# Softmax sums carried through TensorE in the first and the last attention layer of a four-layer graph network

### What does this kernel compute?

```python
# layer 0 (conv)
logits = jnp.einsum('ehd,ehd->eh', q[dst], k[src]) / jnp.sqrt(jnp.float32(D))
seg_max = jax.ops.segment_max(logits, dst, num_segments=n)
expv = jnp.exp(logits - seg_max[dst])
denom = jax.ops.segment_sum(expv, dst, num_segments=n)
attn = expv / denom[dst]
agg = jax.ops.segment_sum(attn[:, :, None] * v[src], dst, num_segments=n)
...
# layer 3 (last): attention and scan
e = jax.nn.leaky_relu(s_src[src] + s_tgt[tgt], 0.2)
exp_e = jnp.exp(e - jnp.max(e))
denom = jax.ops.segment_sum(exp_e, tgt, num_segments=n)
attn = exp_e / (denom[tgt] + 1e-16)
agg = jax.ops.segment_sum(proj[src] * attn[:, :, None], tgt, num_segments=n)
...
y = _mamba(x[perm], ...)   # h = dA_t * h + dBx_t, step by step over the nodes
```

### Which lines change?

Four things change in the code. In `conv` and `last` DVE multiplies the PSUM sum by the factor straight into `acc`, and PE adds `acc` with a ninth matmul against the identity to the sum of the chunk's slots, so that the carried sum and the slots meet in PSUM; the factor comes from one more ScalarE exponential (`fade`, in SBUF). In `last` the denominators become one more column of each head, written by ScalarE as in `conv`, and one PSUM region takes the place of two. In `conv` ScalarE copies the mask into a 33rd column of the products `dots`, which DVE's reduction then adds with the rest, and ScalarE copies the tile's query row into PSUM. In `last` the engines read one control word per tile in place of two, with tile 0 unrolled; DVE makes the next tile's step sizes (`front_soft_out`) ahead of the product that waits for the scan's sums (`finish_y`).

```diff
...
+            later_word = kp["sched"][:, LATER_WORD, 1:T]
+            st.do(v.tensor_scalar(later_word, kp["sched"][:, LATER_CODE, 1:T], COUNT_BITS, None, ALU.logical_shift_left))
+            st.do(v.tensor_tensor(later_word, later_word, kp["sched"][:, LATER, 1:T], ALU.bitwise_or))
...
+        def code_of(word):
+            return word >> COUNT_BITS, word & ((1 << COUNT_BITS) - 1)
+        if isinstance(t, int) and t == 0:
+            code = read(LATER_CODE, 0, (CHUNKS_MAX // 2 << TAIL_BITS) + T)
+            later = read(LATER, 0, E // S + 2)
+        else:
+            code, later = code_of(read(LATER_WORD, 0, (CHUNKS_MAX // 2 << COUNT_BITS + TAIL_BITS)
+                                       + (T << COUNT_BITS) + E // 2 // S + 2))
...
+        fade = sb("fade", [P, H]) if pe_sums else None
         red = None if pe_sums else sb("red", [P, F])
-        dots = sb("dots", [P, S, F]) if layer == "conv" else None
+        dots = sb("dots", [P, S, H, D + 1]) if layer == "conv" else None
...
-                v.wait_ge(extras_in[b], (u + 1) * 16)
+                if layer != "conv":
+                    v.wait_ge(extras_in[b], (u + 1) * 16)
                 lg = logit[:, 0:S, :]
                 if layer == "conv":
-                    st.do(v.tensor_tensor(dots[:], rows[b][:, :, 0:F], over_slots(own[:], S), ALU.mult))
+                    st.do(v.tensor_tensor(dots[:, :, :, 0:D], rows[b][:, :, 0:F].rearrange(per_head, h=H),
+                                          over_slots(own[:], S).rearrange(per_head, h=H), ALU.mult))
                     v.wait_ge(probs_in, w.chunk(a, b) + 1)
-                    st.do(v.tensor_reduce(lg, dots[:].rearrange(per_head, h=H), X, ALU.add))
+                    v.wait_ge(extras_out, w.chunk(a, b) + 1)
+                    st.do(v.tensor_reduce(lg, dots[:], X, ALU.add))
                 else:
                     st.do(v.tensor_tensor(logit2[:], rows[b][:, :, F:F + H], over_slots(own[:, 0:H], S), ALU.add))
                     st.do(v.scalar_tensor_tensor(lg, logit2[:], 0.2, logit2[:], ALU.mult, ALU.max))
-                st.do(v.tensor_tensor(lg, lg, over_dims(extras[b][:], H), ALU.add))
+                    st.do(v.tensor_tensor(lg, lg, over_dims(extras[b][:], H), ALU.add))
...
+                if pe_sums:
+                    v.wait_ge(probs_in, c + 2)
...
-                    v.wait_ge(added, c + 1)
-                    if second:
-                        v.tensor_copy(acc[:], by_head(ps_sum[0])).then_inc(added, 1)
-                    else:
-                        v.tensor_tensor(acc[:], acc[:], by_head(ps_sum[0 if b == 1 else 1]), ALU.add
-                                        ).then_inc(added, 1)
-                    v.wait_ge(added, c + 2)
-                    st.add(v.tensor_tensor(acc[:], acc[:], over_dims(prob[:, S, :], D + 1), ALU.mult))
+                    v.tensor_tensor(acc[:], by_head(ps_sum[0 if b == 1 else 1]), over_dims(fade[:], D + 1),
+                                    ALU.mult).then_inc(added, 1)
...
-                    v.wait_ge(added, chunks + 1)
-                    v.tensor_tensor(acc[:], acc[:], by_head(ps_sum[1]), ALU.add).then_inc(added, 1)
-                    v.wait_ge(added, chunks + 2)
-                st.do(v.reciprocal(part[:], acc[:, :, D] if pe_sums else den[:]))
+                total = by_head(ps_sum[1]) if pe_sums else None
+                st.do(v.reciprocal(part[:], total[:, :, D] if pe_sums else den[:]))
                 st.do(v.tensor_scalar(part[:], part[:], kp["has_edges"][:, bass.ds(t, 1)], None, ALU.mult))
                 return v.tensor_tensor(out[:].rearrange(as_heads, h=H),
-                                       acc[:, :, 0:D] if pe_sums else acc[:].rearrange(as_heads, h=H),
+                                       total[:, :, 0:D] if pe_sums else acc[:].rearrange(as_heads, h=H),
...
+                if layer == "conv":
+                    v.wait_ge(own_in, t + 1)
+                else:
+                    st.add(v.tensor_copy(own[:, 0:H],
+                                         kp["er"][:, bass.ds(t, 1), 0:H].rearrange("p a h -> p (a h)")))
...
+                if layer == "conv":
+                    act.wait_ge(extras_in[b], (w.uses(a, b) + 1) * 16)
+                    act.activation(dots[:, :, :, D], over_dims(extras[b][:], H), ACT.Copy).then_inc(extras_out, 1)
                 act.wait_ge(logits_ready, w.chunk(a, b) + 1)
                 act.activation(prob[:], logit[:], ACT.Exp, scale=float(D) ** -0.5 if layer == "conv" else 1.0
                                ).then_inc(probs_ready, 1)
                 if pe_sums:
+                    act.activation(fade[:], logit[:, S, :], ACT.Exp, scale=float(D) ** -0.5)
...
+            def own_query(t):
+                if layer == "conv":
+                    act.activation(own, tile_of(kp["a"], t), ACT.Copy).then_inc(own_in, 1)
...
+                begins = isinstance(a, int) and b == 0
                 for s in range(S):
                     ins = pe.matmul(ps_sum[min(b, 1)], ident, work[b][:, s, :, :].rearrange("p h d -> p (h d)"),
-                                    start=s == 0, stop=s == S - 1)
+                                    start=s == 0, stop=begins and s == S - 1)
+                if not begins:
+                    pe.wait_ge(added, w.chunk(a, b) + 2)
+                    ins = pe.matmul(ps_sum[min(b, 1)], ident, acc[:].rearrange("p h d -> p (h d)"),
+                                    start=False, stop=True)
                 ins.then_inc(summed, 1)
...
+        DW = F + H
+        work = [sb(f"work{b}", [P, S, DW])[:] for b in range(2)]
+        work.append(spare_room[:, 2 * NS * P:2 * NS * P + S * DW].rearrange("p (s f) -> p s f", s=S))
...
-        ps_sum = [bank[3][:, 0:F], bank[3][:, F:2 * F]]
+        ps_sum = bank[3][:, 0:DW]
...
+                pe.wait_ge(probs_in, w.chunk(j, b) + 1)
                 pe.wait_ge(added, w.chunk(j, b) + 2)
+                begins = b == FIRST_BUF
                 for s in range(S):
-                    ins = pe.matmul(ps_sum[bank_of(b)], kp["ident"][:], work[b][:, s, :], start=s == 0, stop=s == S - 1)
+                    ins = pe.matmul(ps_sum, kp["ident"][:], work[b][:, s, :], start=s == 0, stop=begins and s == S - 1)
+                if not begins:
+                    ins = pe.matmul(ps_sum, kp["ident"][:], acc[:], start=False, stop=True)
                 ins.then_inc(summed, 1)
...
+                act.activation(fade[:], logit[:, S, :], ACT.Exp)
+                act.activation(work[b].rearrange("p s (h d) -> p s h d", h=H)[:, :, :, D], logit[:, 0:S, :], ACT.Exp
+                               ).then_inc(probs_in, 1)
...
-                n, c = w.uses(j, b), w.chunk(j, b)
-                first, second = b == FIRST_BUF, b == SECOND
+                c = w.chunk(j, b)
                 v.wait_ge(probs_ready, c + 1)
-                v.tensor_tensor(work[b].rearrange(per_head, h=H), rows[b][:, :, 0:F].rearrange(per_head, h=H),
+                v.tensor_tensor(work[b].rearrange(per_head, h=H)[:, :, :, 0:D], rows[b][:, :, 0:F].rearrange(per_head, h=H),
                                 over_dims(prob[:, 0:S, :], D), ALU.mult).then_inc(released[b], 1)
+                v.wait_ge(probs_in, c + 1)
                 st.add(v.tensor_copy(top, new_top[:]))
-                st.add(v.tensor_tensor(den[:], den[:], prob[:, S, :], ALU.mult))
-                st.add(v.tensor_reduce(part[:], prob[:, 0:S, :].rearrange("p s h -> p h s"), X, ALU.add))
-                acc_h = acc[:].rearrange(as_heads, h=H)
+                total = ps_sum.rearrange(as_heads, h=H)
                 if before is not None:
                     v.wait_ge(summed, c)
-                    v.tensor_tensor(tile_of(kp["a"], before), acc[:], ps_sum[1], ALU.add).then_inc(added, 1)
-                elif not first:
+                    v.tensor_copy(tile_of(kp["den"], before), total[:, :, D])
+                    v.tensor_copy(tile_of(kp["a"], before).rearrange(as_heads, h=H), total[:, :, 0:D]
+                                  ).then_inc(added, 1)
+                elif b != FIRST_BUF:
                     v.wait_ge(summed, c)
-                    v.wait_ge(added, c + 1)
-                    if second:
-                        v.tensor_copy(acc[:], ps_sum[0]).then_inc(added, 1)
-                    else:
-                        v.tensor_tensor(acc[:], acc[:], ps_sum[0 if b == 1 else 1], ALU.add).then_inc(added, 1)
-                    v.wait_ge(added, c + 2)
-                    st.add(v.tensor_tensor(acc_h, acc_h, over_dims(prob[:, S, :], D), ALU.mult))
+                    v.tensor_tensor(acc[:].rearrange(as_heads, h=H), total, over_dims(fade[:], D + 1), ALU.mult
+                                    ).then_inc(added, 1)
                 st.wait()
-                st.do(v.tensor_tensor(den[:], den[:], part[:], ALU.add))
...
-                g.add(v.memset(den[:], 0.0))
...
-                finish_y(st, t)
                 if front:
```

(64 more changed lines are left out.)

### What did one profiled run look like?

The page is one execution under the profiler, slowest core; times in us unless marked ns, Lnnn a source line. Parts: engine busy times, 40 slices in busy tenths (PEclk is TensorE's granted clock), DMA queues, the critical chain, the costliest instruction groups (busy, mean ns, idle before and its releaser), DMA issues. The chain is left out here.

```text
span 6838.0 us, 76315 instructions
## 1 busy us (share of the span) xinstructions
PE 3801.8 (56%) x18888; PEld 3079.2 (45%) x18889; DVE 4714.7 (69%) x8168; ACT 1556.3 (23%) x3334; POOL 4347.0 (64%) x4208
## 2 busy tenths in 40 slices
PE   4654455554436777777212222237976767777656
PEld 4243333333326666666211111116865656666544
DVE  9487788888863333334477788877856788777766
ACT  6023111212110111111100000003543344444322
POOL 1601677776657777777577777766976777666411
PEclk7876777777767888888655555558988888877877
DMA  3435566656542333333233333324433444443200
GB/s 98 111 117 177 141 173 174 166 161 169 148 111 82 94 94 87 93 95 86 59 84 100 93 85 102 92 70 126 129 93 92 131 136 127 140 125 114 89 29 15
DMA packets 486279, 753.14 MB, mean 110 GB/s; under 512 B 264022, under 2 KB 339360, under 8 KB 479251
## 3 DMA queue, kind: packets, MB, share of 16 engines
q0 software_dynamic: 222080, 560.97, 29.6%
q1 hardware_dynamic: 240070, 79.11, 5.0%
q10 hardware_dynamic: 24006, 111.69, 4.2%
HBM read 744.81 MB, written 87.48 MB: 122 GB/s over the span
## 5 line engine op out<-in xcount | busy, mean ns | idle before, releaser
L2394 POOL DMA_INDIRECT m_rows<-scratch_gat,m_index x928 | 927.0, 999 | 448.1 <-issue 279.5
L1016 POOL DMA_INDIRECT conv_rows<-scratch_kv,conv_index x928 | 929.4, 1002 | 389.0 <-issue 255.1
L1918 POOL DMA_INDIRECT rel_rows<-scratch_x,rel_index x928 | 926.8, 999 | 300.9 <-issue 279.6
L1016 POOL DMA_INDIRECT gat_rows<-scratch_gat,gat_index x928 | 931.3, 1004 | 291.2 <-issue 278.9
L1291 PE MATMUL conv_ps<-conv_work,k_ident 128*128 128x264 f32 x1856 | 671.2, 538 | 716.8 <-DVE conv_work L1091 630.2
L1291 PEld LDWEIGHTS conv_ps<-conv_work,k_ident 128*128 128x128 f32 x1856 | 501.2, 277 | 886.7 <-issue 742.0
L2193 PE MATMUL rel_ps<-rel_factor,rel_rows 128*128 128x128 f32 x3712 | 586.0, 332 | 239.9 <-DMA rel_rows<-scratch_x,rel_index 207.5
L2193 PEld LDWEIGHTS rel_ps<-rel_factor,rel_rows 128*128 128x128 f32 x3712 | 568.1, 245 | 252.0 <-DMA rel_rows<-scratch_x,rel_index 143.8
L2464 PE MATMUL m_ps<-m_work,k_ident 128*128 128x256 f32 x1664 | 479.3, 452 | 184.7 <-DVE m_acc L2712 138.3
L718 PE MATMUL gat_ps<-k_ident,gat_cur 128*128 128x128 f32 x50 | 17.2, 448 | 932.2 <-DVE gat_cur L1143 932.2
L2464 PEld LDWEIGHTS m_ps<-m_work,k_ident 128*128 128x128 f32 x1664 | 375.0, 231 | 277.0 <-DVE m_acc L2712 160.0
(11 more groups left out here) (528 smaller groups left out, 8660.2 us busy)
## 6 DMA issues: line engine op xcount, KB each, us to landing
m_bc<-scratch_bc ACTq DMA_DIRECT2D x25, 2048.0 KB
scratch_pairs<-c_logs ACTq DMA_DIRECT2D x25, 1600.0 KB
d_pairs<-scratch_pairs SPq DMA_DIRECT2D x25, 1600.0 KB
conv_rows<-scratch_kv,conv_index POOLq DMA_INDIRECT x928
rel_rows<-scratch_x,rel_index POOLq DMA_INDIRECT x928
gat_rows<-scratch_gat,gat_index POOLq DMA_INDIRECT x928
m_rows<-scratch_gat,m_index POOLq DMA_INDIRECT x928
scratch_kv<-p_row ACTq DMA_DIRECT2D x25, 256.0 KB
```

What stands on the lines that cost most here:

```text
L1016: pool.indirect_dma_start(out=rows[b][:, s, :], out_offset=None, in_=table, in_offset=bass.IndirectOffsetOnAxis(ap=index[b][:, s:s + 1], a ...
L1918: pool.indirect_dma_start(out=rows[b][:, g, :], out_offset=None, in_=dr["x1"], in_offset=bass.IndirectOffsetOnAxis(ap=index[b][:, g:g + 1] ...
L2394: pool.indirect_dma_start(out=rows[b][:, s, :], out_offset=None, in_=dr["gat3"], in_offset=bass.IndirectOffsetOnAxis(ap=index[b][:, s:s + ...
```

### How long did it take before?

| what | value |
|---|---|
| median of 3 runs | 6836.13 us (6809.57 to 6837.66) |
| profiled execution | 6839.71 us, span 6838.0 us |
| DVE busy | 4714.7 us, 69% of the span |
| POOL busy | 4347.0 us, 64% |
| PE busy | 3801.8 us, 56% |
| ACT busy | 1556.3 us, 23% |
| gathers of `conv` (L1016) | 928, mean 1002 ns, 640.5 to 1984.3 us of the span |
| gathers of `last` (L2394) | 928, mean 999 ns, 5088.4 to 6453.4 us of the span |

### What did the forecast say?

Both stages were taken to hang between GpSimd's gathers and VectorE's freeing of row buffers; 80 us kept in conv and 70 us in the last layer made 150 us off 6836 us: 6686 us, between 6630 and 6760 us.

### Faster or slower?

Run time went down by 0.88%.

The changed kernel takes 6771.13 us (median of 5 runs, 6765.27 to 6772.2) against 6834.99 us for the kernel before in the same comparison: a ratio of 0.9912 with a 95% interval of 0.9897 to 0.9927. It is faster by 0.9%, 64 us, where 150 us were forecast, and the time lies 11 us above the top of the range. The profiled execution has a span of 6767.5 us, 70.5 us less than before.

A forecast was written before the change was run, and what follows sets the result against it.

The forecast's parts named there:

- 95 us of VectorE work: In conv: 74 us from 116 chunks plus 21 us from 25 tiles, of which 80 us was kept as time.
- the ceiling: GpSimd's waits for VectorE's weighing, 117.7 us in conv, 158.9 us in last layer, as the most a faster VectorE can give.
- The largest term, the accumulator's add of 0.42 us: In conv each of 116 chunks loses this add; with the mask's add it makes 74 us.
- the mask's 0.22 us: In conv each of 116 chunks loses the mask's add on VectorE, 0.22 us, part of the 74 us.
- the query row's copy and the last add: In conv each of 25 tiles loses both, about 0.42 us each, 21 us more.
- Heavy tiles: In both stages, tiles with many chunks reach GpSimd's pace earlier; so 80 us kept in conv, 70 us in last layer.
- The moved product: In the last layer, moving the scan's product behind the step sizes hides most of its 36.6 us of waiting.
- the three denominator steps: In the last layer each chunk loses three tiny steps, estimated at 0.4 us with their hand-off, within 95 us.
- The time named for the other side: About 6920 us, if a serial loop held in every chunk of both stages, costing 0.7 us net; slower had chance 0.04.
- The control word: In the last layer, reading one control word per tile in place of two was priced at nothing.
- The ninth matmul: On TensorE, 5.25 us of slot matmuls per chunk become 5.9 us; late chunks of a last-layer tile wait for TensorE.
- a serial loop of sums and multiply in every chunk: Strongest way to the other side: the carried sum makes VectorE's multiply wait for the ninth matmul; slower had chance 0.04.

### Why was the forecast too large?

**The main cause.** The forecast took 95 us of VectorE work out of the first layer and kept 80 us of it as time. The layer's gathers became 18.3 us shorter (1343.8 to 1325.5 us). VectorE really lost the work (1122.70 us busy in 1367 us before, 1042.73 us in 1346 us after), but its wait for gathered rows rose from 41.6 to 169.5 us. What set the layer after that small gain was the pair of row buffers that take turns: with five row buffers in place of three (and for them one control word more per tile), the changed kernel's gathers took 1255.6 us and the kernel 6707.58 us in place of 6771.13 us; the waits of GpSimd for the weighing fell from 101.0 to 14.4 us. With five buffers in both kernels the change is worth 68 us of the layer's gathers (1323.6 to 1255.6 us) and 122 us of the kernel's time (6829.91 to 6707.58 us), against 64 us with three. So most of the saving was there, and the buffers kept it from showing.

**The step that failed** is the ceiling: the forecast read GpSimd's 117.7 us of waiting for the weighing as time that a faster VectorE gives back. That wait fell to 101.0 us only. It ends when a buffer is released, and the release comes after the landing of the rows and VectorE's operations up to the weighing. The largest term, the accumulator's add of 0.42 us, stands behind that release, and of the mask's 0.22 us a longer reduction took back a part (2.29 us over 2,048 elements before, 2.35 us over 2,112 after). Of a buffer's round only about 0.15 us per chunk was removed (0.22 less 0.07), and per tile the query row's copy and the last add, 0.42 us each. A dead add of 0.42 us per chunk, whose result nothing uses, 49 us in all, made the gathers only 6.0 us longer behind the release and 13.0 us longer ahead of it, so most of the added work fell into slack on either side.

One round in a light tile after the change was made up of 10.10 us of gathers, 2.70 us until the rows were there, 9.28 us up to the end of the weighing and 0.78 us until the buffer's next gather: 22.86 us, where two groups of gathers and a scatter are 22.1 us of issue. The Trainium skill, on its page "Trainium Kernel Development and Optimization", section "Best Practices", advises to double-buffer so that transfers and compute overlap. These runs show that two buffers in turn overlap them and still set the time when one round is longer than that issue.

**Heavy tiles.** That tiles with many chunks reach GpSimd's pace was forecast, and holds: in the last layer GpSimd issued 464 gathers, 603 us at 1.30 us each, in the 605 us from 5,319 to 5,924 us of the span after the change. There a tile of 5 chunks went from 54.7 us to 51.8 us (median spacing of the tiles' starts on VectorE; after the change single tiles took 51.4 to 54.2 us), and 40 gathers at 1.30 us are 52.0 us; no saving beyond that can show. A tile of 4 chunks went from 51.2 to 48.0 us, and its 32 gathers would take 41.6 us: here GpSimd still waits for VectorE's weighing, though VectorE is busy in 270 us of 357 and waits for ScalarE and TensorE in part of the rest. The forecast kept 70 us here, and the gathers became 47.1 us shorter.

**The moved product.** In the last layer the change puts the product that waits for the scan's sums behind the next tile's step sizes, and the forecast let that hide most of 36.6 us of VectorE's wait. That wait fell to 12.4 us, but the wait for ScalarE's exponential rose from 35.0 to 84.1 us. In ScalarE's program the gates that need this product stand ahead of the exponential of a tile's third chunk, and the product now came later: for the 25 third chunks VectorE waited 6.9 us before, 59.2 us after, and 6.8 us with the old order put back. With the old order the kernel took 6766.93 us, not to be told from 6771.13 us. The term was worth nothing that shows.

**The sums.** The 95 us of the first layer hold 25 adds twice: the trace before has 116 (66 adds and 25 copies of the sum in the chunks, 25 adds at the tiles' ends), not 116 and 25 more, which is 10.5 us too much; and the reduction's 7.7 us more were left out. VectorE's busy time fell by 80 us; that this is also the figure that the forecast kept, for another reason, is chance. In the last layer there were 91 adds and copies, 37.8 us and not 48.7, as a tile's first chunk has none and its last add became a copy; the three denominator steps, an estimate of 0.4 us per chunk without a row, took 0.54 us by their durations, which overlap with their neighbours. VectorE's busy time fell by 70 us there, not 95. The time named for the other side, 6920 us, does not follow from its own terms: 0.7 us in each of the 232 chunks of both stages would be 162 us, 6998 us.

**What was left out or minor.** The control word was priced at nothing; VectorE's wait at the start of a tile in the last layer fell from 51.8 us in 23 places to 25.9 us in 20, about 1 us per tile; that this is the control word was not tried by itself. The ninth matmul takes 0.6 us where the eight take 5.88 us, and VectorE's wait for TensorE's sums in the last layer rose from 27.2 to 32.6 us. The way in which the time might have ended on the other side, a serial loop of sums and multiply in every chunk, did not come: 32.6 us is all of it in the last layer, and in the first the multiply waited for no sum. Direction and kind were right: the change made the kernel faster, by 0.9%.

How the last layer's 47.1 us split between the add, the denominators and the control word was not tried, so the cause there is argued and not shown.

### What carries over to other kernels?

Before you price an operation on an engine that shares buffers with a gather, ask on which side of the release it lies, and add up the round: issue, landing, work up to the release, restart. If the round is longer than the issue of all the buffers' gathers, what a faster consumer saves behind the release comes back as its own wait for rows (128 us more of it here), and a deeper rotation makes the saving count. If both sides of a buffer wait for each other in the list of waits (169.5 and 101.0 us here), suspect the buffers, and try one or two more.

### What did the runs show of the hardware?

In the first layer of the changed kernel the rows of a group of 8 gathers (each of 128 rows of 2 KB) were there for VectorE 2.70 us after the last gather's instruction had ended, in the round described above, and 2.8 us in the median of 72 such waits. A released buffer's next gather started 0.78 us after the weighing's end, 0.79 us in the median. Neither was in the sum.

The page "DMA: Bandwidth & Descriptors" of the Trainium skill, section "Anatomy of one DMA — SWDGE (gpsimd) path", fits a transfer issued from GpSimd as 2.0 us plus its bytes over 436e3 per us, which would be an estimate of 2.6 us for 128 x 2 KB. The trace's 2.70 us agrees with it when counted from the end of the gather's instruction; from its start it is 3.69 us.

In one tile of the last layer after the change ScalarE spent 2.56 us of the 3.50 us between the end of its wait for the scan's product (at 6031.90 us) and the third chunk's exponential (at 6035.40 us) on two table loads of 1.28 us each, one ahead of the gates and one ahead of the exponential. So a late product cost the exponential more than the gates' own 1 us.
